# Decoder layer, cross attention: one pass of scores with tokens on partitions, exponentials and their sums by ScalarE, reciprocals through DRAM

### What does this kernel compute?

```python
def _L0_xattn_ref(query, key, value, Wq, bq, Wk, bk, Wv, bv, Wo, bo):
    # 16 heads of 32; query: normalised x; key, value: ctx (2, 154, 512)
    q = proj(query, Wq, bq)
    k = proj(key, Wk, bk)
    v = proj(value, Wv, bv)
    scores = jnp.einsum('bhqd,bhkd->bhqk', q, k) / jnp.sqrt(jnp.float32(D_K))
    attn = jax.nn.softmax(scores, axis=-1)
    ctx = jnp.einsum('bhqk,bhkd->bhqd', attn, v)
    ctx = ctx.transpose(0, 2, 1, 3).reshape(B, Sq, D_MODEL)
    return ctx @ Wo.T + bo
x = x + _L0_xattn_ref(_layernorm(x, axis=-1), ctx_1024, ctx_1024, ...)
x = x + _L0_ffn_ref(_layernorm(x, axis=-1), ...)
```

### What does the change do?

Scores are made once, with tokens on partitions. VectorE takes the negated maximum of each (token, head) from the score bank, ScalarE reads the same bank with that maximum as its bias, writes exponentials with the heads innermost (a stride of four elements) and accumulates their sum in the same instruction. TensorE turns the exponentials, five banks a group; ScalarE copies banks 0 and 3 to SBUF, VectorE 1, 2 and 4. The numerators' matmuls stay. The reciprocal is taken of 64 sums a token tile, turned, written to DRAM and read back broadcast over 32 partitions; GpSimd normalises and splits (VectorE and ScalarE in the last block). The output projection lags five groups, the turning for the experts six. The scale goes into the keys' weights and bias. The queries' ring falls from six slots to three, and `x` moves by token tiles.

```diff
-    BANKS, SBANKS = 3, 2
+    SBANKS, TBANKS, BANKS = 3, 2, 2
+    ON_ACT = (0, 3)
+    ON_DVE = (1, 2, 4)
+    O_LAG, T_LAG = 5, 6
...
+                def maximum(n, v):
+                    dve.wait_ge(s_full, MU * n + v + 1)
...
+                    nc.vector.tensor_reduce(dst.rearrange("p t j -> p (t j)") if t == t_end else dst[:, :, 0], src, AX.X,
+                                            ALU.max, negate=True).then_inc(top_set, 1)
...
+                def weights(n, v):
...
+                    act.wait_ge(top_set, MU * n + v + 1)
+                    for at, (t, j) in enumerate(PIECES[v]):
+                        last = nc.scalar.activation(prob[:, n % 2, t, 0:KEYS, j],
+                                                    s_bank[(MU * n + v) % SBANKS][:, at * KEYS:(at + 1) * KEYS], ACT.Exp,
+                                                    bias=top[:, n % 2, t, j:j + 1],
+                                                    accum_out=den[:, i % 2, t, g * HG + j:g * HG + j + 1])
+                    last.then_inc(s_read, 1)
...
+                def turned_weights(n, j):
+                    if n >= 2:
+                        act.wait_ge(num_full, n - 1)
+                    act.wait_ge(t_full, SU * n + j + 1)
+                    nc.scalar.copy(ring[:, n % 2, j], t_bank[(SU * n + j) % TBANKS][:]).then_inc(t_act, 1)
...
+                def turn_weights(n, j):
...
                     for t in range(TT):
-                        mm = nc.tensor.transpose(bank_of(i, "MT")[:, t * P:(t + 1) * P], mxp[:, t], ident[:])
...
+                        src = prob[:, n % 2, t, 0:P, j] if j < HG else prob[:, n % 2, t, P:KW].rearrange("p k j -> p (k j)")
+                        mm = nc.tensor.transpose(t_bank[at % TBANKS][:, t * P:(t + 1) * P], src, ident[:])
+                    mm.then_inc(t_full, 1)
...
-                    if j < HG:
-                        mm = nc.tensor.matmul(out, k_w[:, i // BLK, j, g, 0:P], q3[:, slot_of(i, g), j], start=True,
-                                              stop=True)
...
-                        nc.tensor.matmul(p_den[j * HD:(j + 1) * HD, :], one_col[:, g], slot(i, g, j), start=(g == 0),
-                                         stop=False, skip_group_check=True)
...
-                            mm = nc.tensor.matmul(bank_of(i, "R", g)[:, cols], spread[:, g], rec[:, s, cols],
-                                                  start=(s == HI), stop=(s == LO), skip_group_check=True)
...
+                def spread_rec(i):
+                    sp.wait_ge(act_read, ACT_AT[("R", i)])
+                    sp.dma_start(rec_dram[i], rec_row[:]).then_inc(row_out, 16)
+                    sp.wait_ge(row_out, 16 * (i + 1))
...
+                    for j in range(HG):
+                        sp.dma_start(rec[j * HD:(j + 1) * HD], rows[j:j + 1].broadcast_to([HD, G, TB])).then_inc(rec_in, 16)
...
+                for n in STEPS:
+                    ahead, now, out = live(n + 1), live(n), live(n - O_LAG)
+                    if ahead:
+                        scores(n + 1, 0)
+                    if now:
+                        turn_weights(n, 0)
+                    if live(n - 1):
+                        heads(n - 1)
+                    if ahead:
+                        scores(n + 1, 1)
+                    if now:
+                        turn_weights(n, 1)
+                    if live(n - 1):
+                        rests(n - 1)
...
+                    if out:
+                        out_proj(n - O_LAG, 0, 6)
```

More of the change, by code:

```diff
@@ L1290, in attend_cross @@
+    JOBS = [("CK", 0, g) for g in range(G)] + [("CV", 0, n) for n in range(2)]
+    for n in STEPS:
+        JOBS += [("R", n // G)] if live(n) and n % G == G - 1 else []
+        JOBS += [("O", n - O_LAG)] if live(n - O_LAG) else []
+        JOBS += [("T", n - T_LAG)] if live(n - T_LAG) else []
+        JOBS += fetch_jobs(n)
     POS = {key: n for n, key in enumerate(JOBS)}
-    BANKS, SBANKS = 3, 2
-    ON_ACT = [n for n, key in enumerate(JOBS) if key[1] in ("T", "MT")]
-    DVE_AT = {key: n + 1 for n, key in enumerate(VECTOR_JOBS)}
@@ L1294, in attend_cross @@
-    ACT_AT = {JOBS[n]: at + 1 for at, n in enumerate(ON_ACT)}
+    ACT_AT, DVE_AT = {}, {}
+    for key in JOBS:
+        at = ACT_AT if key[0] in ("T", "R") else DVE_AT
+        at[key] = len(at) + 1
     with ExitStack() as ctx:
@@ L1468, in _ @@
-                stores(NBLK - 1)
+                sp.dma_start(x[:].rearrange("p t d -> p (t d)"), x1_dram[0]).then_inc(late_in, 16)
+                sp.dma_start(ctx_t[:], a["ctxT"][1].rearrange("(c p) n -> p c n", p=P)).then_inc(ctx_in, 16)
+                for n in STEPS:
+                    if n >= 1 and live(n + QRING - 1):
+                        load_q(n + QRING - 1)
+                    if live(n - T_LAG):
+                        store_x(n - T_LAG)
+                    if n - 3 >= TT and live(n - 3):
+                        load_x(n - 3)
+                    if fetch_jobs(n - 2)[:1] == [("CK", (n - 2) // G // BLK + 1, 2)]:
+                        place_keys((n - 2) // G // BLK + 1, range(HG))
+                    if n == LAST - G + 1:
+                        first_units()
+                    if n == N - 1:
+                        first_last_part()
+                    if live(n) and n % G == G - 1:
+                        spread_rec(n // G)
+                    if live(n - T_LAG) and (n - T_LAG) % TT == TT - 1:
+                        store_x3((n - T_LAG) // TT)
@@ L1552, in _ @@
-                first_low((4, 5, 6))
+                for n in range(N):
+                    if live(n - T_LAG):
+                        reciprocal_std(n - T_LAG)
+                    if live(n - 4):
+                        normalise(n - 4)
+                        add_bias(n - 4)
+                        normalised_high(n - 4)
+                        normalised_low(n - 4)
+                first_sums()
+                for n in range(N, N + T_LAG):
+                    reciprocal_std(n - T_LAG)
+                    if live(n - 4):
+                        add_bias(n - 4)
+                    if n > N + 1:
+                        first_low(((0, 1), (2, 3), (4, 5), (6,))[n - N - 2])
@@ L1651, in _, with context @@
-                take_num(NBLK - 1, G - 1)
-                reciprocal_high(NBLK - 1, 0)
-                reciprocal_high(NBLK - 1, 1)
-                normalised(NBLK - 1)
-                act.wait_ge(num_full, G * NBLK)
+                def context(b, g):
+                    if b == 0 and g == 0:
+                        act.wait_ge(bk_set, 1)
+                    act.wait_ge(filled, POS[("CK", b, g)] + 1)
+                    nc.scalar.activation(k_nat[b][:, HI, g], bank_of("CK", b, g)[:, 0:KW], ACT.Identity,
+                                         bias=bk[:, g:g + 1]).then_inc(k_hi, 1)
@@ new lines, in turned @@
+                def turned(m):
+                    if m % TT == 0 and m:
+                        act.wait_ge(x3_out, 16 * (m // TT))
+                    act.wait_ge(filled, POS[("T", m)] + 1)
+                    nc.scalar.copy(x3[:, :, tile_cols(m)], bank_of("T", m)[:].rearrange("p (c n) -> p c n", c=C))\
+                        .then_inc(act_read, 1)
+                act.wait_ge(ctx_in, 32)
+                for g in range(G):
+                    context(0, g)
+                act.wait_ge(dve_read, DVE_AT[("CK", 0, G - 1)])
@@ new lines, in _ @@
+                for r, s in enumerate((HI, HI, LO)):
+                    for j in range(HG // 2, HG):
+                        act.dma_start(key_rows(0, r, j), key_source(0, s, j)).then_inc(k_in, 16)
+                for n in range(-1, N):
+                    ahead, now = live(n + 1), live(n)
+                    if ahead:
+                        weights(n + 1, 0)
+                    if now:
+                        turned_weights(n, 0)
+                    if ahead:
+                        weights(n + 1, 1)
+                        weights(n + 1, 2)
+                    if now and n % G == G - 1:
+                        rec_out(n // G)
+                    if ahead:
+                        weights(n + 1, 3)
+                    if now:
+                        turned_weights(n, 3)
+                    if ahead:
+                        weights(n + 1, 4)
+                    if live(n - T_LAG):
+                        turned(n - T_LAG)
+                    for key in fetch_jobs(n):
+                        if key[0] == "CK":
+                            act.wait_ge(w_lo, 1)
+                            context(*key[1:])
+                    if ahead:
+                        weights(n + 1, 5)
+                    if n == 1:
+                        nc.scalar.copy(wo[:, HI], wo_raw).then_inc(w_hi, 1)
@@ L1657, in _ @@
+                for t in range(TT):
+                    act.wait_ge(last_divided, t + 1)
+                    if t == 0:
+                        act.wait_ge(filled, POS[("O", LAST - 1)] + 1)
```

(197 more changed lines are left out.)

744 lines of the change are left out of this document (246 added, 498 removed).

### What did one profiled run look like?

The page is one execution under the profiler, slowest core; times in us unless marked ns, Lnnn a source line. Parts: engine busy times, 40 slices in busy tenths (PEclk is TensorE's granted clock), DMA queues, the critical chain, the costliest instruction groups (busy, mean ns, idle before and its releaser), DMA issues.

```text
span 2453.0 us, 33616 instructions
## 1 busy us (share of the span) xinstructions
PE 2350.3 (96%) x12584; PEld 1779.7 (73%) x12584; DVE 1349.7 (55%) x2168; ACT 1049.9 (43%) x1893; POOL 791.4 (32%) x754
## 2 busy tenths in 40 slices
PE   7999998999997999999799999999999999999998
PEld 6888885566665465555578878888888888888887
DVE  5555456777764455554654557444564445644444
ACT  3556566776741333333354445333343333433332
POOL 1444454433330122223577764111111111111111
PEclk9999999999996999999899999999999999999999
DMA  7655447666637344452456544654346444464442
GB/s 203 167 135 146 113 104 189 202 191 176 187 113 181 83 117 120 149 149 92 171 173 210 183 157 178 209 176 145 125 141 212 174 138 136 139 207 137 137 140 83
DMA packets 129553, 379.60 MB, mean 155 GB/s; under 512 B 14736, under 2 KB 37008, under 8 KB 110864
## 3 DMA queue, kind: packets, MB, share of 16 engines
q1 hardware_dynamic: 128848, 376.70, 49.9%
q10 hardware_dynamic: 544, 0.75, 0.1%
HBM read 246.20 MB, written 103.81 MB: 143 GB/s over the span
## 4 chain that ended last, share of the span: by engine, by line
PE 49%; DVE 1%; issue 0%; ACT 0%; DVEq 0%
PE ex_pg L2653 31%; PE ex_pd L2669 17%; DVE ex_xb L2470 0%; PE ex_pd L2619 0%; DVE ex_up L2490 0%; PE ex_pd L2630 0%; DVE ex_acc L2507 0%; ACT ex_xb L2320 0%; DVE stage L2466 0%; DVE ex_ht L2499 0%; DVE ex_lg L2408 0%; DVE ex_rank L2442 0%; DVE ex_rank L2441 0%; DVE ex_gt L2439 0%; DVE ex_rank L2440 0%
## 5 line engine op out<-in xcount | busy, mean ns | idle before, releaser
L2653 PE MATMUL ex_pg<-ex_xb,first_wg 128*128 128x512 f32 x3360 | 820.6, 391 | 12.7 <-DVE ex_up L2490 7.4
L2653 PEld LDWEIGHTS ex_pg<-ex_xb,first_wg 128*128 128x128 f32 x3360 | 631.3, 188 | 153.4 <-issue 16.4
L2669 PE MATMUL ex_pd<-ex_wd,ex_ht 128*128 128x512 f32 x1920 | 486.4, 389 | 2.9 <-issue 2.6
L2669 PEld LDWEIGHTS ex_pd<-ex_wd,ex_ht 128*128 128x128 f32 x1920 | 360.0, 188 | 79.1 <-issue 4.5
L2507 DVE SCALAR_TENSOR_TENSOR ex_acc<-ex_pd,ex_share,ex_acc 128x512 f32<-128x512 f32 x320 | 239.6, 749 | 302.4 <-PE ex_pd L2669 302.2
L2327 ACT COPY ex_m<-ex_pg 128x512 f32<-128x512 f32 x240 | 140.8, 586 | 383.6 <-PE ex_pg L2653 383.4
L2271 POOL TENSOR_TENSOR ex_h<-ex_g,ex_up 128x512 f32<-128x512 f32 x80 | 103.3, 1291 | 553.3 <-issue 469.4
L425 POOL TENSOR_TENSOR pr_ks_sum<-pr_ks_sum,pr_kp 128x512 f32<-128x512 f32 x128 | 165.1, 1290 | 161.7 <-DVE pr_kp L573 150.7
L2331 ACT ACTIVATE ex_g<-ex_g 128x512 f32<-128x512 f32 x160 | 101.2, 632 | 238.0 <-DVE ex_g L2483 165.6
L2263 POOL TENSOR_TENSOR ex_wd<-stage,ex_wd 128x512 fp32r<-128x512 f32 x80 | 105.5, 1342 | 260.1 <-ACT ex_wd L2308 260.1
L1572 ACT ACTIVATE cr_ring<-cr_s_bank 128x512 f32<-128x512 f32 x160 | 89.2, 602 | 162.6 <-PE cr_s_bank L1869 135.2
(11 more groups left out here) (225 smaller groups left out, 3439.1 us busy)
## 6 DMA issues: line engine op xcount, KB each, us to landing
first_wg<-w_scratch SPq DMA_DIRECT2D x60, 1024.0 KB, 5.1
first_wg<-w_scratch SPq DMA_DIRECT2D x60, 768.0 KB, 4.4
w_scratch<-first_wg SPq DMA_DIRECT2D x20, 1792.0 KB, 6.8
stage<-in_units SPq DMA_DIRECT2D x60, 512.0 KB, 6.9
qk<-pr_kq SPq DMA_DIRECT2D x192, 128.0 KB, 2.4
qk<-q_scratch SPq DMA_DIRECT2D x96, 256.0 KB, 4.8
cr_q<-xq_scratch SPq DMA_DIRECT2D x96, 256.0 KB, 5.4
q_scratch<-pr_kq SPq DMA_DIRECT2D x128, 128.0 KB, 2.3
```

Of the source, the lines that this page charges most:

```text
L2653: mm = nc.tensor.matmul(pg[f][BANK[j]][:], wg[:, f, j, s, c * P:(c + 1) * P], xb[:, j, m, c * TB:(c + 1) * TB], start=(k == 0 and j in FRESH),
L2669: mm = nc.tensor.matmul(bank_of("D", n, i)[:], ht[:, s, f, k, t * P:(t + 1) * P], wd[:, n % 2, m, f * D:(f + 1) * D], start=(at == 0), sto ...
```

### How fast was the old version?

| | |
|---|---|
| time, median of 3 runs | 2458.64 us (2458.32 to 2460.63) |
| span of the profiled execution | 2453.0 us |
| busy: PE, DVE, ACT, POOL | 96%, 55%, 43%, 32% |
| first projection of the context keys in cross attention | 744.6 us |
| first matmul for the maxima (L1841) | 761.6 us |
| first matmul of the second scores (L1869) | 783.0 us |
| last numerators (L1916) begin | 1182.0 us |
| first matmul of the experts' stage (L2619) | 1209.3 us |

### What was expected?

TensorE sets the time before; afterwards three engines near 10 us a group overlap incompletely, giving 11.7 us a step. Cross attention ends at 762 + 33 x 11.7 + 27 = 1175 against 1209 us: 2425 us, 8 in 10 between 2386 and 2466.

### Did it help?

Change in run time: -2.5%.

The kernel after takes 2396.31 us (2395.49 to 2399.01, 4 runs) against 2458.86 us (4 runs) of the kernel before: a ratio of 0.975 (0.9736 to 0.9764), 62.6 us faster. The two profiled executions, one of each kernel, differ by 55.9 us (spans 2397.1 and 2453.0 us), and all of that lies in cross attention: from the first projection of the context keys to the first matmul of the experts it was 744.6 to 1209.3 us, and is 744.9 to 1153.2 us, 56.3 us less.

What follows compares the result with a forecast made beforehand.

Steps and rivals of the forecast that it cites:

- Faster, 2425 us within 2386 to 2466, 34 us less: Whole kernel: 2425 us, 8 in 10 between 2386 and 2466; faster by over 0.2% with chance 0.79, slower 0.16.
- cross attention end at 1175 us: End of cross attention: 762 + 33 x 11.7 + 27 = 1175 us against 1209 us, 34 us less.
- TensorE's floor falls from 12.5 to about 10 us a group: Cross attention, four heads in a block: 4.7 us of matmuls removed, 2.7 us of transposes added, reciprocals' spreading gone.
- ScalarE comes to about 10 us and VectorE to about 9: Per group: ScalarE's sixteen exponentials 6.2 us, about 8 with copies, about 10 with accumulating output; VectorE about 9.
- 33 x 11.7: Cross attention's loop from 762 us: 32 steps and one step of filling, each at 11.7 us.
- The 392 ns of a 160-column activation: ScalarE's exponentials: a 160-column activation with a bias operand takes 392 ns, so sixteen take 6.2 us a group.
- The accumulating output: ScalarE's exponentials: summing, shown by no row, taken at 0.1 to 0.2 us each, brings ScalarE to about 10 us.
- Steps don't overlap fully: Cross attention: three engines near 10 us, coupled through three score and two turning banks, won't overlap fully; 11.7 us a step.
- The first scores begin at 762 us instead of 783: Start of cross attention: block 0's early maxima, their turning and a 5.1 us DMA wait no longer stand ahead.
- The filling: Start of cross attention: one step of filling follows the first scores at 762 us.
- The tail stays near 27 us: End of cross attention, after the 33 steps: about 27 us, as before.

### Why was the prediction right, and where its sizes were off?

The main cause: TensorE sets the pace of cross attention before and after, and the change gives it less to do. A step is the work on one group of four heads in one block of tokens, 32 in all. Over the 31 steps from the first numerators to the last TensorE's busy time fell by 47.5 us (365.6 to 318.1) while its idle time stayed (21.8 and 20.9 us), and the time of the stretch fell by 48.4 us. The start ahead of it became 15 us shorter and the tail behind it 7 us longer. Two runs show that TensorE's work is a cause and not a companion: the kernel before with only a quarter of its denominator matmuls took 2422.2 us, 36.5 us less than before, and the kernel after with two more sets of numerator matmuls on TensorE took 2431.8 us, 35.5 us more than after, with every step that has no idle time longer by the whole 1.7 us that was added. The kernel after with ScalarE's two copies of turned exponentials per step made twice, 27 us more of ScalarE's busy time in that stretch, took 2401.7 us, 5 us more. No run adds or removes work of VectorE, which was busy for 8.5 of 9.7 us of a step without idle time; what its share costs isn't shown.

- *Faster, 2425 us within 2386 to 2466, 34 us less.* The direction and the range held; the time was 2396.3 us, 62.6 us less. Of the 29 us more, some 22 us stand in the traces: the forecast had cross attention end at 1175 us and it ended at 1153.2 us, the loop of steps 28 us shorter than forecast and the tail 7 us longer. The other 7 us are the difference between the medians (62.6 us) and the two executions that were profiled (55.9 us).
- *TensorE's floor falls from 12.5 to about 10 us a group, by 4.7 us of removed scores and sums, the spreading of the reciprocals, and 2.7 us of added transposes.* It held: in a steady block of four steps of the kernel after (40.7 us, against 50.0 before) TensorE is busy for 39.8 us, 9.95 us a step, and the twenty transposes of one step took 2.4 us, counted from the start of each four to the start of what follows.
- *ScalarE comes to about 10 us and VectorE to about 9, three engines near 10 us don't overlap, so 11.7 us a step.* This is the step that was mis-sized, and it hid some 28 us: the loop from the first scores to the last numerators took 357.7 us (761.9 to 1119.6) and not 33 x 11.7 = 386, that is 10.8 us a step. The 392 ns of a 160-column activation is its duration, and durations of neighbours on ScalarE overlap: an exponential lasted 552 ns in the mean, but from start to start an exponential took 0.38 us with the read of its sum and 0.30 us without. The accumulating output, taken at 0.1 to 0.2 us with no row to go by, cost 0.08 us. ScalarE was busy for 8.0 us a step (248.9 / 31) and VectorE for 8.2 (253.1 / 31), each with about a quarter of the time free. With the sums left out the kernel took 2394.2 us, 2 us less.
- *Steps don't overlap fully.* True, but ScalarE's work is a small part of it, and only at the start. Of TensorE's 20.9 us of idle time between the first and the end of the last numerators, 5.5 us are waits for queries, 4.5 us for the reciprocals, 3.9 us for exponentials in the first block, 2.8 us for the second batch's keys and values, and 2.8 us a wait at 819 us that the trace puts down to exponentials for the matmul and to queries for its weight load. Taking waits of one kind away need not pay: with the store that held up the queries' loads moved behind them the kernel took 2394.9 us, 1.4 us less, and TensorE met waits for the reciprocals in place of those for queries.
- *The first scores begin at 762 us instead of 783.* They began at 761.9 us. The filling takes part of it back: the first numerators come 15 us earlier, not 21.
- *The tail stays near 27 us.* It took 33.6 us (1119.6 to 1153.2): five output projections stand there in place of four, and the first of the last block waits for a VectorE that has taken over the division. After that wait it runs at half clock, 5.49 us for twelve matmuls against 3.02 for a later twelve.

The loop by blocks, from the start of the first numerators of a block to that of the next (of the last block to its last numerators), with the granted clock of the kernel after:

| block | before, us | after, us | change | clock after |
|---|---|---|---|---|
| 1 | 39.9 | 40.5 | +0.6 | 0.88 |
| 2 | 50.0 | 45.6 | -4.4 | 0.95 |
| 3 | 61.1 | 54.6 | -6.5 | 0.97 |
| 4 and 5, each | 50.0 | 40.7 | -9.3 | 1.00 |
| 6 | 49.9 | 42.7 | -7.2 | 0.96 |
| 7 | 49.0 | 43.4 | -5.6 | 0.96 |
| 8, three steps | 35.6 | 28.8 | -6.8 | 1.00 |

A steady block (4 and 5) gained 9.3 us, and the first gained nothing: TensorE, which has no output projections yet there, was busy for 32.6 of its 40.5 us, and ScalarE for 9.05 of 9.5 us in one of its steps. This block alone keeps back 10 us of the 24 us that lie between 72 us (9.3 us for every four of 31 steps) and 48. Most of the rest is in the blocks with the second batch's keys (2 and 3) and in blocks 6 and 7, where waits for queries of 1.6 and 2.3 us were each followed by a step with a mean clock of 0.89 and 0.85. How much of it is clock and how much waiting no run separates.

The tail in the timeline of the kernel after, and its windows with the granted clock (the column behind the five engines):

```profile
1119.54 3.04 PE L1928 MATMUL cr_bank<-cr_wo,cr_u 128*128 128x512 f32 x12
1125.80 1.09 PE L1937 MATMUL cr_bank<-ident,cr_xn 128*128 128x128 f32 x4 [3.23 <-DVE cr_xn L1744]
1130.09 5.49 PE L1928 MATMUL cr_bank<-cr_wo,cr_u 128*128 128x512 f32 x12 [3.20 <-DVE cr_x L1727]
...
1136.43 3.02 PE L1928 MATMUL cr_bank<-cr_wo,cr_u 128*128 128x512 f32 x12
```

```profile
1126.00:1130.00 4.00, 0.89 (x4) 0.49 (x3) 3.92 (x7) 2.33 (x5) 0.00 (x0) 0.50 0.00 0
1130.00:1135.60 5.60, 5.51 (x14) 4.24 (x15) 2.62 (x6) 0.00 (x0) 1.79 (x2) 0.50 0.44 94
1136.40:1139.50 3.10, 3.02 (x12) 2.18 (x12) 2.36 (x5) 1.48 (x4) 1.85 (x3) 1.00 0.60 246
```

TensorE had 0.9 us of work in the four microseconds to 1130, and then ran 5.6 us at 1.2 GHz.

### What carries over to other kernels?

Where one engine is full in every window, price a change by that engine's work first. Give the engines that take over the work a bound by start-to-start times from a timeline, since their mean durations overlap and overstate the load. ScalarE at 80 to 88% beside a full TensorE cost almost nothing here, although it sat in a ring of three banks with it. Compare whole blocks with whole blocks: the best step took 9.7 us and the mean of a steady block 10.2. And the gain of a steady block is not multiplied by all blocks: the first block, the change of batch and late data kept back a third of it, and removing one wait uncovered the next.

### What was not expected of the hardware?

VectorE's normalisation of one tile (L1744) takes 1.50 us in most of its instances after (1495 ns in the median) and took 544 ns before, the same instruction on the same shape. In most steps it now starts just behind GpSimd's multiplication of the numerators, at 1004.76 us beside 1004.69, and ends 0.28 us after it:

```profile
1004.69 1.29 POOL L1505 TENSOR_TENSOR cr_num<-cr_num,cr_rec 128x512 f32<-128x512 f32 x1
```

```profile
1004.76 1.50 DVE L1744 TENSOR_SCALAR cr_xn<-cr_x,cr_mv,cr_rstd 128x512 f32<-128x512 f32 x1
```

At the start of cross attention a VectorE operation on 4 columns (L1748) took 4.35 us while GpSimd cleared 5120 columns in 4.37 us (both from 744.8 us), and the keys' projection waited 3.0 us behind it. The Trainium skill's page "SBUF — State Buffer", section "Who interferes with whom", states that VectorE and GpSimd share a pair of ports and that, when a VectorE operation uses that pair too, the second of the two to issue is blocked until the first has finished, with `tensor_scalar` among the operations that can be concerned. The trace agrees with it in both places, with 1.50 us against 0.54 and 4.35 us for 4 columns. The eight of the 32 instances in the kernel after that have no GpSimd instruction beside them took 0.54 to 0.55 us, as this one:

```profile
1037.69 0.55 DVE L1744 TENSOR_SCALAR cr_xn<-cr_x,cr_mv,cr_rstd 128x512 f32<-128x512 f32 x1
```

No run here moved GpSimd's work away.

Turning the exponentials of the first 128 keys, which lie four elements apart, has weight loads of 197 to 219 ns in one step, and turning the last keys, which lie densely, 139 to 143 ns by the same line in the same step. The price for TensorE was small: four transposes take 0.38 or 0.39 us from their start to that of the next scores with the spaced source, and 0.35 us with the dense one.
